# An audio tower kernel: expert-of-batch and delta projections in one stage, key rows re-laid in DRAM, values placed in PSUM by ScalarE

### What is the reference?

```python
h = conv(x)                                          # (8, 750, 128)
h = h + attention(layernorm(h))
# expert of the batch: one of 16 experts for each of 8 sequences
scores = softmax(mean(x, axis=1) @ Wg + bg);  idx = argmax(scores)
h = h + gate[:, :, None] * (x @ We[idx] + be[idx])   # x = layernorm(h)
# delta rule: 8 heads of 16, x = layernorm(h)
q, k, v = heads(x @ Wq), heads(x @ Wk), heads(x @ Wv);  beta = sigmoid(heads(x @ Wb))
q = q / norm(q);  k = k / norm(k)
def step(S, inp):
    pred = einsum('bhk,bhkv->bhv', kt, S)
    S = S + einsum('bhk,bhv->bhkv', kt, bt * (vt - pred))
    return S, einsum('bhk,bhkv->bhv', qt, S)
h = h + (layernorm(y) * ln_g + ln_b) @ Wo             # y: the outputs of the steps
# 64 experts, each token in two of them by hash buckets, capacity limited; gelu MLP
h = h + routed_experts(layernorm(h))
```

### Which lines change?

- One stage in place of two (`expert_and_projections`): each sequence's expert weights have a semaphore of their own; GpSimd scales weights and bias and adds the bias; the product of sequence b+2, its residual and layer norm are placed between the steps of the projections of sequence b. The layer norm's moments and root are made for each sequence. ScalarE makes the normalised rows, where VectorE made them.
- `v_all` is stored chunk by chunk. Before the first coefficient store, 32 DRAM-to-DRAM transfers write the key rows again in the order in which the delta loop reads them, in pieces of 32 numbers, and the stage ends only once they have landed; the loop then reads the rows of three chunks with 8 transfers, where it had 8 for each chunk.
- In the delta loop ScalarE writes the values of the next chunk into the PSUM bank (`put_values`), where GpSimd copied them and TensorE added them with an identity matmul. The solved values go to `u_all`, in padded tiles of 64 columns.
- In `finish`, the tiles of 64 columns are turned by transposes. On TensorE the second part of the routing rows is turned just ahead of the scores, and the ranks move from step 3 to step 6 of a turn; VectorE takes the scores (`chosen`) in step 1, where it took them in step 0, and the ranks in step 0 of the next turn.

```diff
+                pool.wait_ge(s["gates_kept"], 1)
+                for b in range(B):
+                    pool.wait_ge(w_picked[b], 16)
+                    nc.gpsimd.tensor_tensor(w_sel[:, b, :], w_sel[:, b, :], gates[:, b:b + 1].broadcast_to([128, D]), ALU.mult
+                                            ).then_inc(s["w_gated"], 1)
+                    pool.wait_ge(b_picked[b], 16)
+                    nc.gpsimd.tensor_tensor(b_sel[:, b, :], b_sel[:, b, :], gates[:, b:b + 1].broadcast_to([128, D]), ALU.mult
+                                            ).then_inc(s["b_gated"], 1)
+                    pool.wait_ge(s["b_gated"], b + 1)
+                    rows = h[0:TT, b * NT:(b + 1) * NT, :]
+                    nc.gpsimd.tensor_tensor(rows, rows, b_sel[0:TT, b:b + 1, :].broadcast_to([TT, NT, D]), ALU.add
+                                            ).then_inc(s["bias_added"], 1)
+                pool.wait_ge(s["bias_ready"], 1)
+                for b in range(B):
+                    pool.wait_ge(s["xn_ready"], NT * (b + 1))
+                    rows = h[0:TT, b * NT:(b + 1) * NT, :]
+                    nc.gpsimd.tensor_tensor(rows, rows, bwo[0:TT, :].unsqueeze(1).broadcast_to([TT, NT, D]), ALU.add
+                                            ).then_inc(s["biased"], 1)
...
+                sp.wait_ge(s["index_ready"], 1)
+                for b in range(B):
+                    e = sp.value_load(index[0:1, b:b + 1], min_val=0, max_val=NE - 1)
+                    sp.dma_start(w_sel[:, b, :], io["moe0_we"][bass.ds(e, 1), :, :].rearrange("o p n -> p (o n)")
+                                 ).then_inc(w_picked[b], 16)
+                    sp.dma_start(b_sel[:, b, :], io["moe0_be"][bass.ds(e, 1), :].broadcast_to([128, D])
+                                 ).then_inc(b_picked[b], 16)
...
+                def weighed(b):
+
+                    pe.wait_ge(s["w_gated"], b + 1)
+                    for t in range(NT):
+                        mm = nc.tensor.matmul(psum[5 + t // 3][0:TT, (t % 3) * D:(t % 3 + 1) * D],
+                                              xgT[:, b, t * TT:(t + 1) * TT], w_sel[:, b, :], start=True, stop=True)
...
                     rates(b, 0)
-                    pe.wait_ge(s["k_taken"], b + 1)
+                    if earlier:
+                        pe.wait_ge(s["k_taken"], b)
+                    else:
+                        pe.wait_ge(s["y_taken"], 2)
                     for half, (lo, hi) in enumerate(HALVES):
                         mm = nc.tensor.matmul(psum[5 + half][:, 0:hi - lo], w_v[:], xnT[:, lo:hi], start=True, stop=True)
                     mm.then_inc(s["v_psum"], 1)
                     rates(b, 1)
                     if follows:
                         x_turned(b + 1)
+                    if after_next:
+                        pe.wait_ge(s["v_taken"], b + 1)
+                        weighed(b + 2)
...
+                def root(b):
+                    act.wait_ge(s["var_ready"], b + 1)
+                    nc.scalar.activation(tmp[0:TT, own(b)], var[0:TT, own(b)], ACT.Sqrt).then_inc(s["root_ready"], 1)
+
+                def normalized(b):
+                    act.wait_ge(s["shift_ready"], b + 1)
+                    if b is not first_batch:
+                        act.wait_ge(s["xnT_psum"], b)
+                    for t in range(NT):
+                        col = b * NT + t
+                        nc.scalar.activation(xn[0:TT, t, :], h[0:TT, bass.ds(col, 1), :].rearrange("p o d -> p (o d)"), ACT.Identity,
+                                             bias=shift[0:TT, bass.ds(col, 1)], scale=rstd[0:TT, bass.ds(col, 1)]
+                                             ).then_inc(s["xn_ready"], 1)
...
+                def body(b, earlier, follows, after_next):
                     act.wait_ge(s["kq_psum"], b + 1)
                     for k in range(3):
                         ins = nc.scalar.activation(sq[0:TT, 2 * k:2 * k + 2, :], psum[2 + k][0:TT, :], ACT.Square)
                     ins.then_inc(s["sq_ready"], 1)
-                    if before:
+                    if follows:
+                        root(b + 1)
+                    if earlier:
                         kq_turned(b - 1, 0)
                     act.wait_ge(s["norm_sq"], b + 1)
                     nc.scalar.activation(norm[0:TT, :], norm[0:TT, :], ACT.Sqrt).then_inc(s["norm_ready"], 1)
-                    if before:
+                    if earlier:
                         kq_turned(b - 1, 1)
                     rates(b, 0)
+                    if follows:
+                        normalized(b + 1)
...
+                def residual(b, chain):
+                    dve.wait_ge(s["bias_added"], b + 1)
+                    dve.wait_ge(s["y_psum"], b + 1)
+                    for k in range(2):
+                        rows = h[0:TT, bass.ds(b * NT + 3 * k, 3), :]
+                        chain.add(nc.vector.tensor_tensor(rows, rows, psum[5 + k][0:TT, 0:3 * D].rearrange(
+                            "p (t d) -> p t d", d=D), ALU.add))
+                    chain.settle()
+                    dve.sem_inc(s["y_taken"], 1)
+                    for t in range(NT):
+                        chain.add(nc.vector.bn_stats(stats[0:TT, bass.ds(b * NT + t, 1), :], h[0:TT, bass.ds(b * NT + t, 1), :]))
+                    chain.settle()
+                    moments(nc, dve, chain, stats[:, own(b), :], mean[0:TT, own(b)], var[0:TT, own(b)], tmp[0:TT, own(b)])
+                    dve.sem_inc(s["var_ready"], 1)
...
+                def body(b, earlier, follows, after_next):
+                    y_chain = Chain(dve, s["y_chain"], PER_Y * (b + 1))
+                    chain = Chain(dve, s["dve_chain"], PER_KQ * b)
                     if follows:
+                        residual(b + 1, y_chain)
                     dve.wait_ge(s["sq_ready"], b + 1)
                     chain.link(nc.vector.tensor_reduce(norm[0:TT, :], sq[0:TT, :, :].rearrange("p t (g f) -> p (t g) f", f=F),
                                                        AX.X, ALU.add))
                     dve.sem_inc(s["norm_sq"], 1)
+                    if follows:
+                        scalars(b + 1, y_chain)
...
+                for b in range(B):
+                    for w in range(4):
+                        sp.dma_start(k_turned_dram[w, b % 2, :, :, b // 2, :],
+                                     k_rows_dram[b, :, 32 * w:32 * w + 32].rearrange("(c t) k -> t c k", t=C)
+                                     ).then_inc(s["turned"], 16)
...
+                    if u > 0:
+                        return
                     if not isinstance(c, int):
                         sp.wait_ge(s_psum[1], 2 * (c - RING) + 2)
                     for w in range(4):
                         for odd in range(2):
                             at = 32 * w + 16 * odd
-                            src = k_rows_dram[odd:B:2, bass.ds(c * C, C), 32 * w:32 * w + 32].rearrange("b t k -> t b k")
-                            sp.dma_start(k_rows[at:at + C, u, :, :], src).then_inc(rows_ready[u], 16)
+                            sp.dma_start(k_rows[at:at + C, half].rearrange("t u p k -> t (u p k)"),
+                                         k_turned_dram[w, odd, :, bass.ds(c, RING), :, :].rearrange("t u p k -> t (u p k)")
+                                         ).then_inc(rows_ready[half], 16)
...
-                    nc.gpsimd.tensor_copy(kv[:, u, :, 0:C], k_all[:, :, bass.ds(c * C, C)]).then_inc(kv_ready, 1)
-                    nc.gpsimd.tensor_copy(kv[:, u, :, C:2 * C], v_all[:, :, bass.ds(c * C, C)]).then_inc(kv_ready, 1)
+                    nc.gpsimd.tensor_copy(keys[:, u], k_all[:, :, bass.ds(c * C, C)]).then_inc(keys_ready, 1)
...
-                        pe.wait_ge(kv_ready, 2 * c + 2)
-
-                    pass_gate(pe, rest_kept[x], c + 1, gate)
-                    nc.tensor.matmul(psum[2 * x + bank][:, C * BS * x:C * BS * (x + 1)].rearrange("p (b t) -> p b t", t=C),
-                                     ident[:], kv[:, u, own(x), C:2 * C], start=True, stop=False, skip_group_check=True)
+                        pe.wait_ge(keys_ready, c + 1)
+
+                    pass_gate(pe, v_kept[x], c + 1, gate)
...
+                def put_values(c, x, bank):
+
+                    pass_gate(act, rest_kept[x], c + 1, act_gate)
+                    nc.scalar.activation(
+                        psum[2 * x + bank][:, C * BS * x:C * BS * (x + 1)].rearrange("p (o b t) -> p o b t", o=1, t=C),
+                        v_all[:, bass.ds(c, 1), own(x), :], ACT.Identity).then_inc(v_kept[x], 1)
...
+                    put_values(c + 1, 0, 1 - bank)
...
+                    put_values(c + 1, 1, 1 - bank)
...
                     for g in range(4 * part, min(NG, 4 * part + 4)):
-                        for r, i in PAIRS_OF_TILES[g]:
-                            lo, n = filled(g, r, i)
-                            mm = nc.tensor.matmul(psum[TURNED][r:r + n, (g % 4) * D:(g % 4 + 1) * D],
```

(53 more changed lines are left out.)

475 lines of the change are left out of this document (239 added, 236 removed).

### What does the profiler show before the change?

The page is one execution under the profiler, slowest core; times in us unless marked ns, Lnnn a source line. Parts: engine busy times, 40 slices in busy tenths (PEclk is TensorE's granted clock), DMA queues, the critical chain, the costliest instruction groups (busy, mean ns, idle before and its releaser), DMA issues. The chain is left out here.

```text
span 1893.1 us, 54568 instructions
## 1 busy us (share of the span) xinstructions
PE 1397.2 (74%) x16680; PEld 952.1 (50%) x16680; DVE 1005.8 (53%) x4272; ACT 922.6 (49%) x2423; POOL 420.6 (22%) x575
## 2 busy tenths in 40 slices
PE   8655499999996347745647999998877740899990
PEld 4343134443443245523336777776555530899990
DVE  1378323333334266559957999885556660233333
ACT  1143399999995213452323444443222220777760
POOL 0032200000001000035611111111054544355550
PEclk9876599999998568877755555555656555899995
DMA  3012533333330700113342332331011113876747
GB/s 77 4 49 98 103 50 50 49 49 49 49 49 21 288 7 25 32 54 152 167 167 69 88 88 76 80 88 29 2 29 26 31 27 125 246 206 208 209 128 200
DMA packets 152213, 167.79 MB, mean 89 GB/s; under 512 B 47855, under 2 KB 128957, under 8 KB 150206
## 3 DMA queue, kind: packets, MB, share of 16 engines
q1 hardware_dynamic: 132390, 133.98, 26.5%
q0 software_dynamic: 13504, 26.54, 4.4%
q10 hardware_dynamic: 6232, 6.14, 1.3%
HBM read 101.67 MB, written 66.53 MB: 89 GB/s over the span
## 5 line engine op out<-in xcount | busy, mean ns | idle before, releaser
L652 ACT ACTIVATE att_e<-tower_banks,att_guard 125x750 f32<-125x750 f32 x384 | 336.8, 882 | 31.9 <-PE tower_banks L567 29.0
L567 PE MATMUL tower_banks<-att_piece_b,att_piece_a 96*125 96x375 bf16 x768 | 208.1, 355 | 19.6 <-issue 8.0
L567 PEld LDWEIGHTS tower_banks<-att_piece_b,att_piece_a 96*125 96x125 bf16 x768 | 76.0, 137 | 177.5 <-ACT att_e L652 167.8
L581 PE MATMUL tower_banks<-att_e,att_values 125*32 125x375 f32 x1536 | 163.0, 496 | 0.0
L2127 POOL DMA_INDIRECT result_rows<-experts_y,experts_index x128 | 127.9, 999 | 133.5 <-DVE experts_y L2250 111.2
L1664 POOL DMA_INDIRECT slot_rows<-finish_rows,finish_slot_in x96 | 114.8, 1195 | 168.6 <-issue 97.2
L1210 POOL TENSOR_TENSOR coef_products<-delta_values_k_all 128x675 f32 (+8 forms) x72 | 77.4, 1090 | 258.4 <-PEq L1218 196.2
L1442 PE MATMUL tower_banks<-delta_kv,delta_state 32*32 32x10 f32 x4800 | 112.3, 204 | 24.9 <-ACT delta_state L1488 10.8
L2205 ACT ACTIVATE experts_inner<-tower_banks,routing_b 128x240 f32<-128x240 f32 x256 | 105.8, 461 | 46.4 <-PE tower_banks L2160 46.3
L1224 PE MATMUL tower_banks<-coef_products,tower_block_sum 128*128 128x504 f32 (+5 forms) x192 | 81.4, 577 | 63.6 <-ACTq L1262 45.7
L2160 PE MATMUL tower_banks<-experts_xT,experts_w_chunks 128*128 128x240 f32 x512 | 117.8, 374 | 13.3 <-issue 12.6
(11 more groups left out here) (259 smaller groups left out, 2606.3 us busy)
## 6 DMA issues: line engine op xcount, KB each, us to landing
routing_w<-moe_w SPq DMA_DIRECT2D x128, 256.0 KB
chunk_coefficients<-coef_out SPq DMA_DIRECT2D x8, 2812.5 KB, 8.3
delta_coef<-chunk_coefficients SPq DMA_DIRECT2D x25, 900.0 KB, 5.1
delta_k_rows<-key_rows SPq DMA_DIRECT2D x600, 5.0 KB
head_pieces<-heads_pieces SPq DMA_DIRECT2D x8, 1125.0 KB, 5.3
att_piece_a<-head_pieces SPq DMA_DIRECT2D x96, 93.8 KB
att_piece_b<-head_pieces SPq DMA_DIRECT2D x96, 93.8 KB
slot_rows<-expert_of_batch_zeros POOLq DMA_DIRECT2D x6, 1290.0 KB, 12.2
```

Of the source, the lines that this page charges most:

```text
L567: mm = nc.tensor.matmul(psum[2 * (q % 2) + half][0:TT, 0:HALF], piece_a[:, g, q, j * TT:(j + 1) * TT], piece_b[:, g, q, half * HALF:(half ...
L581: mm = nc.tensor.matmul(psum[4 + half][32 * q:32 * q + 32, 0:HALF], values[0:TT, s % EBUFS, q, :, :].rearrange("p a f -> p (a f)"), e[0:TT ...
L652: nc.scalar.activation(e[0:TT, s % EBUFS, q, :].rearrange("p (a t) -> p a t", a=2), psum_banks[0:TT, 2 * (q % 2):2 * (q % 2) + 2, 0:HALF], ...
```

### How long did it take before?

| | us |
|---|---|
| time, median of 3 runs | 1885.52 (1882.38 to 1891.4) |
| the profiled execution's own time | 1894.9 |
| its span in the trace | 1893.1 |

### What happened to the run time?

New time over old: 0.9707, so faster.

The changed kernel took 1829.16 us (median of 4 runs, 1828.16 to 1831.15) against 1885.99 us for the kernel before: a ratio of 0.9707, 95% interval 0.9689 to 0.9726. The profiled executions are 1826.6 us and 1893.1 us long in the trace, so they differ by 66.5 us where the medians differ by 56.8 us; the profiled execution of before was one of its longer ones, and part of what the traces show between them is that.

What follows compares the result with a forecast made beforehand. Stages run one after another, so changes add, with the delta loop bound by VectorE (279.12 of 330 us busy): 33 - 20 + 17 + 25 = 55, so 1885.5 - 55 = 1830.5 us; predicted 1832 us, range 1785 to 1880.

Steps and rivals of the forecast that it cites:

- Merged stage: Expert and projection stage: first projection about 55 us earlier, less about 22 us for a longer projection loop; net gain 33 us.
- the first term: Merged stage: one semaphore per sequence, and products and layer norm between projections, start the first projection about 55 us earlier.
- The second term: Merged stage: ScalarE's rows and the product lengthen the 12.0 us per-sequence loop by 2.5 to 3 us, losing about 22 us.
- Coefficient stage: 24,000 small key-row pieces queue ahead of the coefficient stores, and the third sequence's buffer comes free late; loss 20 us.
- Delta loop: Of VectorE's waits, 17.2 us for TensorE and 9.7 us for coefficients, 17 of 27 us are gained; VectorE's own work stays.
- Finish: VectorE's 50.0 us wait for scores at the head of turns: taking them after the next mask fills about half; gain 25 us.
- The way to slower: Key-row copy's pieces take two or three times the assumed time, coefficient stage ends 90 us later: about 1905 us; slower 0.10.

### Why was the prediction right in its time, and where its steps were not?

The time was forecast as 1832 us and is 1829.16, but the sum came out by misses that cancel, and that is luck. The gain of some 57 us is mainly that of two rearranged stages. The larger is `finish`, the stage behind the delta loop: with the old `finish` alone put back the kernel took 1858.84 us, 27 to 30 us more, because VectorE again waited 81.8 us for TensorE in it and not 49.5. The other is the merged expert and projection stage: with the two old stages put back it took 1845.73 us, 11 to 17 us more (22.6 us by the traces), because the first key and query projection started 45 us later and the projections behind it took 22.6 us less. The rest is small: the new order of the key rows in DRAM gives 3.7 us of the delta loop, and that ScalarE writes the values, in place of an identity matmul, gives nothing that shows. Taken one at a time, these make 42 to 51 of the 57 us; the remaining 6 to 15 us are not assigned to a part, and the times of the kernel before differ by up to 7 us between groups of runs.

- **Merged stage, forecast as a gain of 33 us: 55 from an earlier start of the first projection, less 22 for slower projections.** The mechanism was right and the first term too large. The first projection started 45.3 us earlier relative to the first gate row, which opens the expert's stage. The wait for weights ended 12.3 us earlier, since one sequence's weights are enough, and the way from there to the first projection took 19.0 us and not 52.0. Of the missing 10 us, 3.7 are VectorE's small operations that stood behind GpSimd's bias additions: with the additions held back the start came 3.7 us earlier. Where the other 6 lie is open. The second term was right in size: from the first to the last projection the two old stages took 83.2 us when they were put back (706.37 to 789.56) and the merged one takes 104.0 us (661.89 to 765.87), which is 20.8, and at a granted clock of 1.00 a sequence takes 13.7 us, where it took 10.7. I had read 12.0 us a sequence from the trace of before. A sequence took 12.0 to 13.3 us there, according to the clock that TensorE was granted, and none had the full clock from end to end.
- **Coefficient stage, forecast as a loss of 20 us, because the small pieces of the key rows' copy stand ahead of the coefficient stores.** Wrong: it took 161.9 us with the copy, 161.2 us before and 161.1 us with the copy taken out again. The pieces do stand ahead of the stores, but the queue is free there: the transfers had a share of 0.00 in the first 16 us of the stage before, and the first store is issued 32 us into it in both kernels. The step that failed is that the copy would hold up the stores. It was over some 31 us into the stage, about 1 us before the first store, and the eight stores were then issued in 114.18 us, where it was 114.25. So it fitted with hardly anything to spare, which the forecast had not worked out; that it fitted is luck.
- **Delta loop, forecast as a gain of 17 us from VectorE's waits for TensorE and for coefficients.** Too large by far: the loop went from 320.6 to 315.3 us. The step that failed is that VectorE's wait for TensorE would shrink with TensorE's work. The identity matmuls, 92.4 us of it, stood in time in which TensorE would have waited anyway: its wait for ScalarE's new state rose from 10.8 to 97.3 us, and VectorE's wait for TensorE stayed, 21.8 us before and 21.1 after. With the matmuls put back the loop took 315.8 us. What there was came from the coefficients' transfers: VectorE's wait for them fell by 9.5 us, of which 4.0 came back as a longer wait for GpSimd. With the key rows loaded chunk by chunk the loop took 319.0 us, with 11.6 us of waits for coefficients. The changed loop itself took 311.8 to 315.3 us in seven traces, so a difference under 3.5 us in it is not shown to be an effect.
- **Finish, forecast as a gain of 25 us, half of the 50.0 us that VectorE waited for the scores, by taking the scores one step later.** Near in size (27 to 30), but the mechanism was only half right. (A turn is one round of the stage's pipeline, made of steps 0 to 6; the scores and the ranks are two parts of the routing.) With the scores alone put back in step 0 of a turn the kernel took 1832.05 us, at most 3 us more: the wait for the scores rose from 3.9 to 22.9 us, but most of that only replaced other waits. VectorE's waits for TensorE rose in all from 49.5 to 56.2 us. With the ranks and places alone put back at the end of the turn it took 1842.78 us, 9 to 14 us more, and these waits were 65.9 us. VectorE then has a gap of up to 3.6 us at the head of each turn, until TensorE has made the next dots and turned outputs; the ranks of the sequence before now stand in it, which leaves 2.1 us of it in the turn looked at, and no longer in front of the next mask. Both put back together cost 17 to 19 us, and the waits were 71.8 us. The last third was not taken apart; by exclusion it lies in TensorE's transposes, banks and order.
- **The way to slower**, a copy of key rows that takes two or three times what was assumed, did not come; by the stage's free 32 us, a copy of twice its 31 us would have held up the first store by some 30 us (an estimate from these two numbers).

So the misses are 20 us of loss that did not come, against about 12 us too much in the delta loop and some 10 (by the traces) to 22 us (by the times) too much in the merged stage, with `finish` 2 to 5 us better than forecast.

### What carries over to other kernels?

A wait in front of an instruction is worth its length only if nothing else bounds the loop: ask what the engine that is freed will wait for next, and add up all waits of the engine that bounds the stage. In `finish` the one wait for the scores fell by 46 us, the sum of VectorE's waits for TensorE by 29.5, and the stage by about the latter. In the delta loop 92 us of TensorE's work left and the length changed by 0.5 us (315.8 us with it, 315.3 without), as VectorE's chain, busy for 281 us, went on at its own pace. In a pipeline written out by hand, look for the gap at the head of a turn and put the work there that is free (the ranks of the sequence before), and not only move the instruction that shows the wait. Two traces of the same code can differ by 6 us in one stage through TensorE's granted clock, so a stage's gain is best read against a kernel in which that stage alone is put back.

### What did the runs show of the hardware that I had not expected?

GpSimd's addition over 125x768 numbers (1.80 us) held up VectorE's small operations on numbers in SBUF for its whole length: 0.17 us became 1.69 and 1.66 us, and these began after GpSimd's and ended with it; with the additions held back they took 0.17 us. VectorE's statistics in the same stretch were not held: six of them took 1.26 us at 648.95 beside GpSimd's addition at 648.92. The Trainium skill, "SBUF — State Buffer", section "SBUF: two separate sides", says that the two engines share a pair of ports as an exclusive lock, for a GpSimd operation against a VectorE operation with two inputs in SBUF or in a 2-port performance mode; the operation with two inputs (line 219, 1.69 us) and the statistics with one input agree with it, and for the scale-and-shift of line 226 (1.66 us), which has one input, no run here shows which mode it was in.

The granted clock of the delta loop was 0.50 with and without the identity matmuls, the lower of the two levels (1.2 GHz), with TensorE busy for 287.80 of 315.8 us as well as for 206.64 of 315.3 us; its small matmuls took 204 ns each in both kernels.

The copy of 3 MB in pieces of 32 numbers within DRAM moved at 91 GB/s in its first 16 us at a share of 0.59 of the transfer engines, and in these 16 us VectorE was busy for 6.81 us and GpSimd for 5.39, as without the copy (6.80 and 5.39).
